# A fused cross-attention and mixture-of-experts kernel: experts applied to gathered tiles of the routed tokens alone

## What was changed

Each token now goes only through its two experts. While the output tiles are made, the normed tokens and the sums x + attention are stored to HBM. For each tile a matmul counts, from the 0/1 choice of experts, how many earlier tokens chose the same expert, and VectorE makes each token's two slots from it, in a region for each expert; indirect DMAs from GpSimd write the token's number to those slots. Once all tiles are counted, VectorE plans 23 tiles (the most that 2048 slots in 8 regions can need at 128 slots a tile; slots that no token took point to a spare row). For each planned tile SyncE reads its 128 token numbers back, GpSimd gathers those rows of normed tokens by index, TensorE transposes them, ScalarE and VectorE split them, and TensorE multiplies with the planned expert's weights, read through a register. All experts' split weights now stay in SBUF. Bias and relu (scaled with 0.5) follow, and GpSimd adds the 128 rows to the output in HBM with an accumulating indirect DMA; each of these waits for the one before.

```diff
+    TILES = TOP_K * NT + E - 1
+    REGION = T
...
+        def we_slot(e):
+
+            return (e + E - EARLY) % E
...
+            def split_o(n):
+                pool.wait_ge(o_hi_done, n - AHEAD + 1)
+                nc.gpsimd.tensor_tensor(o_lo[n % SLOTS], o_lo[n % SLOTS].bitcast(F32), o_hi[n % SLOTS],
+                                        ALU.subtract).then_inc(o_split, 1)
+
+            def place_ids(n):
+                pool.wait_ge(slots_done, n + 1)
+                for k in range(2):
+                    pool.indirect_dma_start(slot_dram, bass.IndirectOffsetOnAxis(ap=slots[:, n, k:k + 1], axis=0),
+                                            token_ids[:, n:n + 1], None).then_inc(ids_placed[n % 2], 16)
+
+            def gather(j):
+                for group, (first, end) in enumerate(ID_GROUPS):
+                    if j == first:
+                        pool.wait_ge(ids_loaded[group], 16 * (end - first))
+                if j >= 4:
+                    pool.wait_ge(xt_turned, j - 3)
+                pool.indirect_dma_start(xg[:, j % 4, :], None, x2_dram,
+                                        bass.IndirectOffsetOnAxis(ap=ids[:, j:j + 1], axis=0)).then_inc(xg_loaded[j % 4], 16)
+
+            def add_rows(j):
+                pool.wait_ge(r_done, j + 1)
+                if j >= 1:
+                    pool.wait_ge(added, 16 * j)
+                pool.indirect_dma_start(out, bass.IndirectOffsetOnAxis(ap=ids[:, j:j + 1], axis=0), r[:, j % 4, :], None,
+                                        compute_op=ALU.add).then_inc(added, 16)
+
+            split_o(2)
             pool.wait_ge(l_spread, 16)
             nc.gpsimd.tensor_tensor(o_sb[0:HD, :], o_sb[0:HD, :], l_bc[:], ALU.mult).then_inc(o_normed, 1)
+            split_o(3)
+            split_o(4)
+            split_o(5)
+            pool.wait_ge(emptied, 48)
+            pool.wait_ge(const_loaded, 64)
+            place_ids(0)
+            split_o(6)
+            place_ids(1)
+            split_o(7)
+            for n in range(2, NT):
+                place_ids(n)
+            for s in range(2):
+                pool.wait_ge(xn_stored[s], 16 * NT // 2)
+            for j in range(4):
+                gather(j)
+            for s in range(2):
+                pool.wait_ge(x1_stored[s], 16 * NT // 2)
+            for j in range(TILES):
+                add_rows(j)
+                if j + 4 < TILES:
+                    gather(j + 4)
+            pool.wait_ge(added, 16 * TILES)
...
+            def load_late(e):
+                for h in range(2):
+                    at = e * NC + h * HALF
+                    sp.dma_start(late_raw[e - EARLY][h], we_v[:, at:at + HALF, :]).then_inc(late_loaded[e - EARLY], 16)
...
+            sp.dma_start(slot_dram.rearrange("(t p) o -> t (p o)", p=P),
+                         constants["empty_slots"].rearrange("(t p) o -> t (p o)", p=P)).then_inc(emptied, 16)
+            sp.dma_start(x2_v[NT], constants["empty_rows"]).then_inc(emptied, 16)
+            sp.dma_start(out_v[NT], constants["empty_rows"]).then_inc(emptied, 16)
+            load_late(5)
+            for n in range(NT):
+                sp.wait_ge(x1_done, n + 1)
+                sp.dma_start(out_v[n], x1[:, n % 2, :]).then_inc(x1_stored[n % 2], 16)
+                if n + 2 < NT:
+                    load_x(n + 2)
+                if n + 3 < NT:
+                    load_o(n + 3)
+                if n == 0:
+                    sp.wait_ge(o_normed, 1)
+                    sp.dma_start(o_dram.rearrange("(h d) t -> d h t", d=HD)[:, last_heads, last_q],
+                                 o_sb[0:HD, :].rearrange("d (g q) -> d g q", g=G)).then_inc(o_stored, 16)
+                if n == 1:
+                    sp.wait_ge(o_stored, 16)
+                    load_late(4)
+                sp.wait_ge(xn_done, n + 1)
+                sp.dma_start(x2_v[n], xn[:, n % 2, :]).then_inc(xn_stored[n % 2], 16)
+            load_late(6)
+            load_late(7)
+            sp.wait_ge(planned, 1)
+            for s in range(2):
+                sp.wait_ge(ids_placed[s], 32 * NT // 2)
+            for group, (first, end) in enumerate(ID_GROUPS):
+                for j in range(first, end):
+                    at = sp.value_load(plan[0:1, 0, j:j + 1], min_val=0, max_val=slot_dram.shape[0] - P)
+                    sp.dma_start(ids[:, j:j + 1], slot_dram[bass.ds(at, P), :]).then_inc(ids_loaded[group], 16)
+                    if j < 3:
+                        expert = sp.value_load(plan[0:1, 1, j:j + 1], min_val=0, max_val=E - 1)
+                        sp.dma_start(b_bc[:, j, :], be[bass.ds(expert, 1), :].squeeze(0).partition_broadcast(P)).then_inc(b_loaded[j], 16)
+            for j in range(3, TILES):
+                sp.wait_ge(z_done, j - 2)
+                expert = sp.value_load(plan[0:1, 1, j:j + 1], min_val=0, max_val=E - 1)
+                sp.dma_start(b_bc[:, j % 3, :], be[bass.ds(expert, 1), :].squeeze(0).partition_broadcast(P)).then_inc(b_loaded[j % 3], 16)
...
+            def load_half(k):
+                e, h = half_of(k)
+                at = e * NC + h * HALF
+                act.dma_start(half_raw[:, k % 2, :, :], we_v[:, at:at + HALF, :]).then_inc(half_loaded[k % 2], 16)
+
+            def round_half(k):
+                act.wait_ge(half_loaded[k % 2], 16 * (k // 2 + 1))
+                nc.scalar.activation(split_of(0, *half_of(k)), half_raw[:, k % 2, :, :], ACT.Copy).then_inc(half_hi_done, 1)
+
+            def round_late(e):
+                act.wait_ge(late_loaded[e - EARLY], 32)
+                for h in range(2):
+                    nc.scalar.activation(split_of(0, e, h), late_raw[e - EARLY][h], ACT.Copy).then_inc(late_hi_done, 1)
+
+            def round_x(j):
+                act.wait_ge(xt_turned, j + 1)
+                if j >= 2:
+                    act.wait_ge(y_done, j - 1)
+                nc.scalar.activation(xt_hi[:, j % 2, :, :], x2_at[j % 2], ACT.Copy).then_inc(xt_hi_done, 1)
...
+            round_late(4)
+            round_late(5)
+            round_x(0)
+            round_x(1)
+            act.wait_ge(late_split, 2)
+            for s in range(2):
+                act.wait_ge(x1_stored[s], 16 * NT // 2)
+            round_late(6)
+            round_late(7)
+            for j in range(TILES):
+                act.wait_ge(z_done, j + 1)
+                if j >= 4:
+                    act.wait_ge(added, 16 * (j - 3))
+                nc.scalar.activation(r[:, j % 4, :], z[:, j % 2, :], ACT.Relu, scale=1.0 / TOP_K).then_inc(r_done, 1)
+                if j + 2 < TILES:
+                    round_x(j + 2)
...
+            def split_x(j):
+                dve.wait_ge(xt_hi_done, j + 1)
+                if j >= 2:
+                    dve.wait_ge(y_done, j - 1)
+                nc.vector.tensor_tensor(xt_lo[:, j % 2, :, :], x2_at[j % 2], xt_hi[:, j % 2, :, :], ALU.subtract).then_inc(xt_split, 1)
...
+            def find_slots(n):
+
+                done = 4 * n
+                dve.wait_ge(counted, n + 1)
+                dve.wait_ge(used_done, n + 1)
+                nc.vector.tensor_tensor(place[:], c_at[n % 2][:, 0, :], used[:], ALU.add).then_inc(place_step, 1)
+                dve.wait_ge(place_step, done + 1)
+                nc.vector.tensor_tensor(placed[:], place[:], chosen[:, n % 2, :], ALU.mult).then_inc(place_step, 1)
+                dve.wait_ge(place_step, done + 2)
+                nc.vector.reduce_max(upper[:], placed[:], AX_X).then_inc(place_step, 1)
+                nc.vector.reduce_sum(both[:], placed[:], AX_X).then_inc(place_step, 1)
+                dve.wait_ge(place_step, done + 4)
+                nc.vector.tensor_copy(slots[:, n, 0:1], upper[:])
+                nc.vector.tensor_tensor(slots[:, n, 1:2], both[:], upper[:], ALU.subtract).then_inc(slots_done, 1)
+                nc.vector.tensor_tensor(used[:], used[:], c_at[n % 2][:, 1, :], ALU.add).then_inc(used_done, 1)
...
+            def make_plan():
+
+                wide = [1, E, E]
+                long = [1, TILES, E]
+                dve.wait_ge(used_done, NT + 1)
+                nc.vector.tensor_tensor(n_used[:], used[0:1, :], regions[0:1, :], ALU.subtract).then_inc(plan_step, 1)
+                dve.wait_ge(plan_step, 1)
+                nc.vector.tensor_tensor(first_part[:], n_used[:].rearrange("p (e o) -> p e o", o=1).to_broadcast(wide),
+                                        rows_of[0:1, :].rearrange("p (o k) -> p o k", o=1).to_broadcast(wide),
+                                        ALU.is_gt).then_inc(plan_step, 1)
...
+                nc.vector.tensor_scalar(plan[:, 0, :], row[:], float(P), None, ALU.mult).then_inc(plan_step, 1)
+                nc.vector.tensor_tensor(shift[:], shift[:], expert_of[:], ALU.add).then_inc(plan_step, 1)
+                dve.wait_ge(plan_step, 16)
+                nc.vector.tensor_scalar(plan[:, 2, :], shift[:], float(E - EARLY), None, ALU.add).then_inc(planned, 1)
...
+            find_slots(NT - 1)
```

(246 more changed lines are left out.)

143 lines of the change are left out of this document (57 added, 86 removed).

## The program it belongs to

```python
def _L0_ffn_ref(x, W_gate, b_gate, W_e, b_e):      # x (4, 256, 512), W_e (8, 512, 512)
    TOP_K = 2
    logits = x @ W_gate + b_gate
    _, top_idx = jax.lax.top_k(logits, TOP_K)
    y_all = jax.nn.relu(jnp.einsum('bsd,edh->bseh', x, W_e) + b_e)
    y = jnp.take_along_axis(y_all, top_idx[..., None], axis=2)
    return y.mean(axis=2)
x = x + _L0_xattn_ref(_layernorm(x, axis=-1), ctx_4096, Wq, Wk, Wv, Wo)
x = x + _L0_ffn_ref(_layernorm(x, axis=-1), W_gate, b_gate, W_e, b_e)
```

## Where the time went without the edit

| | before |
|---|---|
| time, median of 3 (lowest to highest) | 1413.08 us (1407.13 to 1413.32) |
| span of the profiled execution | 1412.1 us |
| PE busy | 1378.8 us (98%) |
| DVE busy | 943.9 us (67%) |
| ACT busy | 723.4 us (51%) |
| POOL busy | 134.9 us (10%) |
| DMA, mean | 53 GB/s |

### One profiled run, no edit

The page is one execution under the profiler, slowest core; times in us unless marked ns, Lnnn a source line. Parts: engine busy times, 40 slices in busy tenths (PEclk is TensorE's granted clock), DMA queues, the critical chain, the costliest instruction groups (busy, mean ns, idle before and its releaser), DMA issues. The chain is left out here.

```text
span 1412.1 us, 18718 instructions
## 1 busy us (share of the span) xinstructions
PE 1378.8 (98%) x6448; PEld 1126.1 (80%) x6448; DVE 943.9 (67%) x1470; ACT 723.4 (51%) x893; POOL 134.9 (10%) x96
## 2 busy tenths in 40 slices
PE   7999999999999999999899999999999999999998
PEld 5889877777996777789777777997777777888887
DVE  6237778765767778467688774777778665665554
ACT  4333565667335665754456667445665752233332
POOL 4130000102100010111001001200010000000000
PEclk9999999999999999999999999999999999999999
DMA  6720001002300000131001002301000235121211
GB/s 218 227 101 20 12 1 34 24 1 79 98 13 1 24 12 23 43 103 32 14 2 34 12 13 79 98 4 54 24 12 23 68 110 167 61 67 45 67 45 60
DMA packets 50096, 74.96 MB, mean 53 GB/s; under 512 B 8240, under 2 KB 30512, under 8 KB 50000
## 3 DMA queue, kind: packets, MB, share of 16 engines
q1 hardware_dynamic: 44112, 51.71, 11.8%
q0 software_dynamic: 5888, 22.03, 4.9%
HBM read 56.75 MB, written 16.84 MB: 52 GB/s over the span
## 5 line engine op out<-in xcount | busy, mean ns | idle before, releaser
L788 DVE TENSOR_TENSOR work<-banks,work 128x1024 fp32r<-128x1024 f32 (+3 forms) x248 | 294.2, 1186 | 158.0 <-ACT banks L722 155.7
L721 ACT ACTIVATE work<-banks 128x1024 fp32r<-128x1024 f32 (+3 forms) x248 | 247.2, 997 | 286.4 <-PE banks L909 278.3
L768 DVE TENSOR_REDUCE a_m_part<-banks 128x1 f32<-128x384 f32 (+1 forms) x640 | 329.7, 539 | 72.3 <-PE banks L883 62.2
L917 PE MATMUL banks<-work,values_hi 128*97 128x512 f32 (+1 forms) x960 | 303.2, 397 | 0.0
L722 ACT ACTIVATE banks<-banks 128x1024 f32<-128x1024 f32 (+3 forms) x248 | 246.0, 992 | 0.0
L883 PE MATMUL banks<-a_kt_hi,a_q_hi 96*128 96x384 f32 (+1 forms) x640 | 203.2, 346 | 3.5 <-DVE a_m_part L768 3.3
L907 PE MATMUL banks<-a_q_hi,a_kt_hi 97*128 97x512 f32 (+1 forms) x480 | 191.6, 399 | 8.2 <-DVE work L788 7.6
L908 PE MATMUL banks<-a_q_lo,a_kt_hi 96*128 96x512 f32 (+1 forms) x480 | 190.9, 398 | 0.0
L909 PE MATMUL banks<-a_q_hi,a_kt_lo 96*128 96x512 f32 (+1 forms) x480 | 189.7, 395 | 0.0
L917 PE MATMUL banks<-work,values_lo 128*97 128x512 f32 (+1 forms) x480 | 189.6, 395 | 0.0
L917 PEld LDWEIGHTS banks<-work,values_hi 128*97 128x97 f32 (+1 forms) x960 | 155.3, 164 | 40.2 <-ACT group_result L731 2.2
(11 more groups left out here) (130 smaller groups left out, 1797.8 us busy)
## 6 DMA issues: line engine op xcount, KB each, us to landing
landing<-context_t POOLq DMA_DIRECT2D x14, 768.0 KB, 7.7
landing<-w_e SPq DMA_DIRECT2D x8, 1024.0 KB, 5.3
queries_t<-queries_leaving SPq DMA_DIRECT2D x24, 256.0 KB, 2.7
queries_landing<-queries_t POOLq DMA_DIRECT2D x16, 384.0 KB, 3.8
sums_spread<-softmax_sums SPq DMA_DIRECT2D x16, 384.0 KB, 3.2
attended_t<-group_result SPq DMA_DIRECT2D x16, 384.0 KB, 3.1
values_lo<-attended_t SPq DMA_DIRECT2D x8, 768.0 KB, 6.1
landing<-wq_t SPq DMA_DIRECT2D x4, 768.0 KB, 6.9
```

The costliest lines, as they stand in the source:

```text
L721: nc.scalar.activation(p_at(0, g)[0:m, cols], s_in[:, cols], ACT.Exp, scale=SCALE)
L768: nc.vector.reduce_max(m_part[:, j, c:c + 1], m_ps[:, n % 2, 0:CHUNKS[c][1]], AX_X).then_inc(mm_reduced, 1)
L788: nc.vector.tensor_tensor(p_at(1, g)[0:m, cols], full[:, cols], p_at(0, g)[0:m, cols], ALU.subtract).then_inc(p_split if whole else p_half ...
L917: last = nc.tensor.matmul(o_ps[0:R, half, :], stationary, moving, start=(t == 0 and n == 0), stop=(t == NTL - 1 and n == 2))
```

## Timing with the edit

The kernel now needs 2.4% more time.

| | before | after |
|---|---|---|
| time, median of 4 (lowest to highest) | 1412.09 us (1407.13 to 1413.32) | 1447.14 us (1443.08 to 1448.13) |
| ratio, 95% interval | | 1.0244 (1.0223 to 1.0266): slower |
| span of the profiled execution | 1412.1 us | 1446.1 us |
| PE busy | 1378.8 us (98%) | 1314.2 us (91%) |
| POOL busy | 134.9 us (10%) | 234.8 us (16%) |

The page of the changed kernel, the span in 40 slices of 36 us: busy tenths of TensorE, the clock that it was granted, and the share of the DMA engines.

A forecast was written before the change was run, and what follows sets the result against it. TensorE bounds the kernel before; after the change, waiting scatters set the expert tiles' step. First product near 1255, plus 4 for the first tile, plus 23 x 4.8 = 110, gives 1369, stated as 1370 us; range 1338 to 1405, faster 0.87.

The forecast's parts named there:

- The saving it counted on: Expert products on TensorE: 41 of 64 expert tiles removed at 2.76 us each, 113 us, all on the critical path.
- the two things it put in their place: On the path instead of products: an idle TensorE wait of 28 us, then accumulating scatters, 23 x 4.8 = 110 us.
- The chain of scatters: Planned expert tiles: each accumulating scatter waits for the one before, 4.8 us a step, 23 x 4.8 = 110 us.
- the start of the first product: First expert product after the last output tile is added at 1227.05: expected near 1255, after 28 us without TensorE work.
- the first tile: First planned expert tile, before the scatters set the pace: 2.8 + 1.4 us, entered as 4 in the sum.
- a handover of 28 us: Last output tile to first product: some 30 small VectorE steps, three transfers of about 3.8 us, last two weight loads split.
- the three transfers in a row: Before the first product: ids scattered, read back and used for a gather, about 3.8 us each.
- 30 VectorE steps of 0.23 us: After the last output tile is added: rank, slots and plan as some 30 small VectorE steps of about 0.23 us.
- The losing case: Scatter and gather cost the GpSimd queue 6.7 us or more a tile: 154 us, end about 1415; slower 0.09.
- The lower end: Planned expert tiles: TensorE paces at 3.2 us a tile, transposition included, instead of the scatters; time 1338 us.

## Review

### Why the prediction was wrong

It forecast 1370 us and a gain; the kernel took 1447.14, a loss of 2.4%. The saving it counted on is there: 41 of 64 products no longer run. What failed are the sizes of the two things it put in their place. The chain of scatters took 39 us more than forecast, the start of the first product came 35 us later, and the first tile, on a slow TensorE clock, took 3.5 us more: together the 77 us between the forecast end, 1369, and the measured one, 1446.1.

**Main cause: the chain of accumulating scatters.** The prediction said that each scatter waits for the one before and that this wait, not TensorE, sets the step. That is right. It sized the step at 4.8 us, from 3.8 us that a plain transfer of that queue took; it is 6.28. 22 steps and the end behind the last one make 148.6 us (1297.45 to 1446.1) instead of 110: 33 us of the excess are the steps, and 6 the end, since the kernel ends 10.4 us after the last scatter starts and not 4.8. With the rows added in turn to four separate outputs, so that no scatter waits for the one before, the kernel takes 1409.35 us, 37.8 less; the step was 4.76 us in the profiled execution, which took 9.6 us more than that. Where the 6.28 come from:

- With scatters that write without adding, the landing falls from 4.9 to 3.1 us and the step to 4.09. So at least 2.2 us of the step are the adding. The 4.8 of the prediction allowed 1.0 us for indices and adding together.
- With the bias loaded three times instead of 23, the step is 5.67: 0.6 us in the mean is the load beside it. The prediction took the transfer as alone on the DMA engines.
- The step also holds 0.75 us between the landing of one and the start of the next, which stood in no term.

The Trainium skill (DMA: Bandwidth & Descriptors, "Anatomy of one DMA — SWDGE (gpsimd) path") fits a transfer of this queue as 2.0 us plus bytes over 436 GB/s, which gives an estimate of 2.6 us for 256 KB. The scatter that only writes took 3.1, near to it, and the one that adds 4.9, for which the fit has no term. The same page ("Rules for kernel authors") says that two accumulating transfers to the same bytes must be kept apart by a wait on the first; no run here shows a sum lost, but it is why the chain can't simply be cut.

**Second cause: the writes of token numbers.** The prediction had a handover of 28 us, in which TensorE has nothing to do, from the last output tile, added at 1227.05, to the first product at 1255. It was added at 1236.5, and the first product came 53.2 us later, at 1289.7. The prediction took each of the three transfers in a row (writing the token numbers, reading them back, gathering the rows) at 3.8 us and did not ask what the earlier writes do to the output stage. They write 128 words of 4 bytes, 16 times, packed into the eight experts' regions, landed in 12.7 us, and slowed the transfers beside them: the load of the last attention tile took 22.9 us instead of 6.9, the last weights 21 and 25 instead of 5.6 and 7.1. With every number written 16 times over into a slot of 64 bytes, and all work still done, the writes land in 2 to 3 us and the kernel takes 1422.17 us, 25.0 less. With the writes left out altogether it takes 1420.79. Whether the 4 bytes or the packing is what costs was not tried apart.

**The rest of the handover.** With the slots of 64 bytes it still took 38.7 us (1228.0 to 1266.7), 11 more than forecast. The largest part is the way to the plan, 20.0 us (1228.0 to 1248.0). The prediction counted 30 VectorE steps of 0.23 us for it, 7 us. The trace shows the norm, three tiles' routing one after another with TensorE's transposes and logits between, and then the plan. At the end come 6.5 us between the gathered rows and the first product in which the last weights are rounded and split; the prediction named that work without a time of its own. TensorE also comes slow out of the pause. In the kernel as changed it did nothing from 1260 to 1280, after 6.6 us of work in the 20 before; its granted clock was 0.50 there, that is its level of 1.2 GHz, and the first product took 5.50 us instead of 2.76.

**The losing case** was named as 6.7 us a tile or more in the scatters. The kernel lost with 6.28, because the handover was too small at the same time; no end of the range had both terms at their worst. With the number writes left out and the rows added to four outputs the kernel takes 1380.23 us, 2.4% faster than before, and inside the range that was given (1338 to 1405). That kernel leaves work out, so it is no proof that the change can win, but it shows where the loss comes from: the products saved were counted rightly, and the data movement that replaces them was not. The lower end, TensorE as the pace at 3.2 us a tile, supposed its full clock; with the waits it was granted 0.81 of it and was busy for 4.4 us a tile.

### What to carry to other kernels

A routed form trades products for transfers by index, and each of them has a place in a chain: price an accumulating scatter from one that adds, with the loads that run beside it, not from a plain transfer, and ask first which of them wait for each other. Here 41 products at 2.76 us (113 us) were given up for a step of 6.28 us on 23 tiles that TensorE could take in 3.2 at its full clock. Count the steps of the last tiles that nothing hides any more, too: 20 us where 7 were forecast. And where words are scattered, try a filled slot of its own for each: 64 bytes instead of 4 was worth 25 us here, part of it in transfers that had nothing to do with the list (the last attention tile landed 16 us sooner).

### What the runs showed of the hardware

- Writes of 4 bytes by index, packed into neighbouring words: 12.7 us for 128 of them, and 2.8 us when the slots are 64 bytes apart and filled. While the packed ones were in flight, other transfers were slower by three to four times (22.9 us instead of 6.9 for 768 KB). The Trainium skill (DMA: Bandwidth & Descriptors, "Specifications") puts the smallest transfer at full rate at 512 bytes, with a read and write back below it; the 64-byte writes are below it too and were fast, so that alone is not what costs.
- Adding rows in memory instead of writing them made the landing 4.9 us instead of 3.1, and the issue on the GpSimd queue 1.58 us instead of 0.99.
- The last scatter starts at 1435.69 and lands after 4.9 us; the span goes on for another 5.5 us in which no engine and no DMA engine shows work. Every kernel here that ends in scatters has it (8 to 11 us from the start of the last scatter to the end); what it is was not tried.
